# Inverse transform of a spectral convolution: rows in runs of eight, four strips of 32 stationary columns, and octets in two halves

## The chip, the core and the metric

The kernel runs on one core of one Trainium2 chip. The metric is the device time of one execution, in microseconds (us), with all inputs in the chip's memory at the start and the whole output there at the end. "Before" is the tuned kernel as it stood; three runs of it took 696.30, 698.58 and 698.97 us, median 698.58 us.

## What is computed

The input `x` has 16 images of 32 channels of 128x128 values. Two layers follow each other, each added to its own input:

```python
def _gn(v, G=32, eps=1e-05):            # 32 groups of 32 channels: each channel by itself
    ...
    return ((g - m) / jnp.sqrt(s + eps)).reshape(v.shape)

x = x + _L0_conv_ref(_gn(x), L0_conv_weight)                            # 9x9 filter per channel, edges repeated
x = x + _L1_conv_ref(_gn(x), L1_conv_weight_real, L1_conv_weight_imag)  # spectral layer

# the spectral layer
x_ft = jnp.fft.rfft2(x, norm='ortho')
x_crop = x_ft[:, :, :mx, :my]                                           # 32 x 32 modes
out_modes = jnp.einsum('bixy,ioxy->boxy', x_crop, w)                    # mixes channels, mode by mode
out_ft = out_ft.at[:, :, :mx, :my].set(out_modes)                       # zeros elsewhere
return jnp.fft.irfft2(out_ft, s=(Hv, Wv), norm='ortho')                 # the inverse: the stage that is changed
```

## The kernel before

The five engines run programs written out by hand, which meet at semaphores; no scheduler sets the order. The first stage (to about 440 us) goes through the images in steps of four channels: it filters, adds, stores the first layer's result `x1` to the output in DRAM, and takes the forward transform. The second stage (about 440 to 523 us) mixes the channels mode by mode (`mix`, L674) and turns the products (`turn`, L691) so that columns can be transformed.

The third stage is the inverse, and it alone is changed. Its unit of work is an **octet**: eight channels of one image, 512 KB of output, 64 octets in all (16 images of 4). An octet `t`, with `k` its place in the image, goes through these steps:

- `columns` (TensorE, L708): 8 matmuls of 128x128 into the bank `ps_c1[k % 2]`, two for each pair of channels.
- `octet` (ScalarE, L875) makes a rounded half-precision copy of it in `pcs`, and `lower` (VectorE, L1128) the rest that the rounding left, also in half precision.
- `rows` (TensorE, L719): the inverse along the other axis, 24 matmuls. The table `hinv` is the stationary operand and `pcs` the moving one. Partitions of `pcs` hold two channels; its 512 columns are four such pairs of 128. A stationary block holds 64 columns (two channels by 32 output rows), and two such blocks fill the upper and the lower 64 output partitions (`half`). The three terms (`n`) are high by high, high by low and low by high. Half of the matmuls go to the bank `ps_c2[0]`, half to `ps_c2[1]`.
- `even` (ScalarE, L880) scales the first bank into a slot of `ob`, `odd` (VectorE, L1134) the second. There are eight slots (`NS`).
- `add` (GpSimd, L514) issues one DMA per octet that adds the slot to what `x1` left in DRAM (`accum_op`). A slot is written again only when its DMA has landed (`s_os`).

With `RO = 4`, an output partition holds four rows of a channel, that is runs of 2 KB, and two such runs (`u`, two channels) per partition:

```python
return out.rearrange("b (t u c) (x r) w -> (b t) (c x) u (r w)", t=NOCT, u=2, r=RO)[t]
...
pool.dma_start(out_oct(t), obs[:, k, :, :], accum_op=ALU.add).then_inc(s_os[k], 16)
```

TensorE's order is `columns` of the next octet, then `rows` of this one, image after image: image 0 is written out, images 1 to 14 run in a loop whose body is one image (four octets, L753), and image 15 is written out again. At the start `placed` holds back octets whose turned products aren't in place yet.

Of the kernel before, what the change touches and what calls it, by code (L numbers as in the profile page):

```python
# [25 lines left out]
P = 128  # L26
KS = 9
R = KS // 2
MODES = 32
# [11 lines left out]
JB = P // KS  # L41
KB = JB * KS
NB = -(-P // JB)
RO = 4


def constants():
# [52 lines left out]
def build(nc, x, filt, w_re, w_im, tab32, tab16, tabb, out):  # L100

    with ExitStack() as ctx:
# [41 lines left out]
        wraw = wflat.rearrange("p (o r n) -> p o r n", o=C, r=2)  # L144
        wpairs = wall[:, 0:NCH * SLOT].bitcast(F16).rearrange("p (c t r n o) -> p c t r n o", c=NCH, t=2, r=2, o=CH)
        NS = 8
        ob = wall[:, 0:NS * OCT * W].rearrange("p (k u r w) -> p k r u w", k=NS, u=2, r=RO)
        obs = wall[:, 0:NS * OCT * W].rearrange("p (k u n) -> p k u n", k=NS, u=2)
        pcs = wall[:, NS * OCT * W:NS * OCT * W + 2 * 512].bitcast(F16).rearrange("p (k t n) -> p k t n", k=2, t=2)
        wmax = sb("wmax", [P, 1])  # L150
        wscale = sb("wscale", [P, 1])
# [174 lines left out]
            return x[b, t * OCT:(t + 1) * OCT].rearrange("c h w -> h c w")  # L326

        def out_oct(t):
            return out.rearrange("b (t u c) (x r) w -> (b t) (c x) u (r w)", t=NOCT, u=2, r=RO)[t]

        def steps(eng, step):

# [128 lines left out]
        @block.gpsimd  # L461
        def _(pool):
            pool.memset(avg[:, :], 1.0 / AVG).then_inc(s_const, 1)
            pool.memset(eps[:, 0:1], GN_EPS).then_inc(s_const, 1)
            pool.memset(eps[:, 1:2], GN_EPS * NPIX).then_inc(s_const, 1)
            pool.memset(squared[:, :], 0.0).then_inc(s_const, 1)
            pool.memset(own_1[:, :], 0.0).then_inc(s_const, 1)
            pool.memset(minus[:, :], -1.0).then_inc(s_z0, 1)
            pool.memset(zeros[:, :], 0.0).then_inc(s_z0, 1)
            pool.wait_ge(s_z0, 2)  # L470


            with pool.Fori(0, B - 1) as b:
                split(pool, b)


            pool.wait_ge(s_x1, NQ * (B - 1))
            pool.memset(xdiag.rearrange("p k t y r q b -> p (k t y r q b)"), 0.0).then_inc(s_d0, 1)
            pool.wait_ge(s_d0, 1)

            def fill(g, k):
                m = NK * g + k
                wait(pool, s_mx, m - 1)
                for q in (2, 3):
                    mine = slice(q * C, (q + 1) * C)
                    src = modes[mine, g, k, :, :, 1, :].rearrange("p t y b -> p (t y) b")
                    dst = xdiag[mine, k % 2, :, :, 0, q, :].rearrange("p t y b -> p (t y) b")
                    pool.tensor_tensor(dst, src, minus[mine, :].unsqueeze(2).broadcast_to([C, 2 * KYC, B]),
                                       ALU.mult).then_inc(s_xp, 1)

            modes_ready(pool, 0, 0)
            for k in range(NK):
                fill(0, k)
                if k == 1:
                    pool.wait_ge(s_xp, 4)
                    pool.wait_ge(s_mc, 2 * B)
                    last_half(pool, 1)
                    pool.wait_ge(s_ll[1], G // 2)
            with pool.Fori(1, G // 2) as g:
                for k in range(NK):  # L500
                    fill(g, k)
            modes_ready(pool, G // 2, 0)
            with pool.Fori(G // 2, G) as g:
                for k in range(NK):
                    fill(g, k)


            for i in range(4):
                pool.wait_ge(s_st[i], 16 * (NSTEP // 4))

            def add(t, k):
                pool.wait_ge(s_oe, t + 1)
                pool.wait_ge(s_oo, t + 1)
                pool.dma_start(out_oct(t), obs[:, k, :, :], accum_op=ALU.add).then_inc(s_os[k], 16)  # L514

            with pool.Fori(0, B * NOCT // NS) as u:
                for k in range(NS):
                    add(NS * u + k, k)
            for k in range(NS):
                pool.wait_ge(s_os[k], 16 * (B * NOCT // NS))  # L520

# [2 lines left out]
        def _(pe):  # L524
# [170 lines left out]
            for g in range(G):  # L695
                for k in range(NK):
                    mix(g, k)
                    if g:
                        turn(g - 1, 2 * k)
                        turn(g - 1, 2 * k + 1)  # L700
            def columns(b, k):
                t = NOCT * b + k
                wait(pe, s_cl, t - 1)
                for i in range(OCT // 2):
                    at = (k * (OCT // 2) + i) * P
                    lhs = ocols[:, bass.ds(b, 1), at:at + P].rearrange("p one n -> p (one n)")
                    for part in range(2):
                        mm = pe.matmul(ps_c1[k % 2][:, i * P:(i + 1) * P], lhs, gw[part], start=part == 0, stop=part == 1)  # L708
                mm.then_inc(s_c1, 1)

            def rows(t, k):
                pe.wait_ge(s_cl, t + 1)
                for i in range(2):
                    wait(pe, s_oo if i else s_oe, t - 1)
                    for r in range(2):
                        for n, (a, part) in enumerate(((0, 0), (1, 0), (0, 1))):
                            src = pcs[:, k % 2, part, :].rearrange("p (u s w) -> p s u w", u=2, s=2)
                            for half in range(2):
                                mm = pe.matmul(ps_c2[i][k % 2][half * 2 * MODES:(half + 1) * 2 * MODES, r * 2 * W:(r + 1) * 2 * W],  # L719
                                               hinv[a][:, 2 * i + r, :], src[:, half], start=n == 0, stop=n == 2)  # L720
                    mm.then_inc(s_c2, 1)

            def placed(blocks):
# [1 line left out]
                pe.wait_ge(s_oa, 8 * (G - 1) + (blocks + 1) // 2)  # L725
                pe.wait_ge(s_ov, blocks // 2)

            def image(b):
                for k in range(NOCT):
                    if k < NOCT - 1:  # L730
                        columns(b, k + 1)
                    elif exists(b + 1, B):
                        columns(b + 1, 0)
                    rows(NOCT * b + k, k)

            for i in range(6):
                turn(G - 1, i)
            placed(2)
            columns(0, 0)
            for i in range(6, 8):  # L740
                turn(G - 1, i)
            placed(4)
            columns(0, 1)
            placed(6)
            rows(0, 0)
            columns(0, 2)
            rows(1, 1)
            placed(8)
            columns(0, 3)
            rows(2, 2)  # L750
            columns(1, 0)
            rows(3, 3)
            with pe.Fori(1, B - 1) as b:  # L753
                image(b)
            image(B - 1)


        @block.scalar
        def _(act):
# [117 lines left out]
            def even(t, u, k):  # L877
                act.wait_ge(s_c2, 2 * t + 1)
                wait(act, s_os[k], 16 * u)
                act.activation(ob[:, k, 0:2, :, :], ps_c2[0][k % 2][:, :].rearrange("p (r u w) -> p r u w", r=2, u=2), ACT.Copy,  # L880
                               scale=wout[:, 0:1]).then_inc(s_oe, 1)

            def octets(u):
                for k in range(NS):
# [13 lines left out]
        def _(dve):  # L898
# [232 lines left out]
            def odd(t, u, k):  # L1131
                dve.wait_ge(s_c2, 2 * t + 2)
                wait(dve, s_os[k], 16 * u)
                dve.tensor_scalar(ob[:, k, 2:4, :, :], ps_c2[1][k % 2][:, :].rearrange("p (r u w) -> p r u w", r=2, u=2),  # L1134
                                  wout[:, 0:1], None, ALU.mult).then_inc(s_oo, 1)

            def octets(u):
                for k in range(NS):
# [30 lines left out]
```

## Time and profile before

| what | value |
|---|---|
| median of three runs | 698.58 us |
| the profiled execution's own time | 697.97 us |
| its span in the profile | 696.3 us (1.7 us less: what lies around the first and last instruction) |
| TensorE matmul, busy | 623.2 us (90%) |
| weight loads | 560.0 us (80%) |
| VectorE, ScalarE, GpSimd, busy | 527.4, 444.7, 248.8 us |
| TensorE's granted clock, mean | 0.967 |
| accumulating DMA queue (q0) | 33.56 MB in 17408 packets |

PE is TensorE's matmuls and PEld its weight loads, DVE is VectorE, ACT is ScalarE and POOL is GpSimd. Each line of a profile stands for instructions of one source line. A busy share over the whole span mixes the three stages; for this change only the last 173 us count, and in them the views by window, the waits and the chain that ended last. DMA shares are of 16 DMA engines, and a share over 100% means that packets overlap.

### The profile page before, as it was taken

The page shows a single profiled execution, that of the slowest core. Times are in us where ns is not written, and L with a number is a line of the kernel's source. Part 1 is how long each engine was busy: PE and PEld are TensorE (multiplying, and loading weights), DVE is VectorE, ACT ScalarE, POOL GpSimd, SP SyncE. Part 2 cuts the span into 40 slices and gives each one's busy share as a digit, 9 for nine tenths or more (in the row PEclk, how much of TensorE's full clock was granted, in tenths as well). Part 3 has the DMA queues.
Part 4 walks back from the last instruction along what each step waited for, and adds up shares of the span by engine and source line. Part 5 has one row for each costly group of instructions (what it writes and reads, how often), then busy time and mean ns, then how long its engine had stood idle before and what let it go on. Part 6 is the DMA issues. An engine that isn't in the chain of part 4 may idle for free.

```text
span 696.3 us, 21441 instructions
## 1 busy us (share of the span) xinstructions
PE 623.2 (90%) x7539; PEld 560.0 (80%) x7539; DVE 527.4 (76%) x1317; ACT 444.7 (64%) x1026; POOL 248.8 (36%) x449
## 2 busy tenths in 40 slices
PE   5999999999999999999999998479999999888850
PEld 3698988989999999999999997268888887777740
DVE  5488999997998988998998765588876765555540
ACT  3865765755877887787787574269996664444430
POOL 0000412421431541540451342765634554444440
PEclk9999999999999999999999999569999999999995
DMA  9299999856655665655655332000007999999999
GB/s 249 75 268 248 263 245 250 228 147 171 176 159 161 173 174 153 174 161 169 172 158 164 115 98 78 5 3 4 4 5 116 205 206 206 206 206 207 206 206 166
DMA packets 161094, 111.08 MB, mean 160 GB/s; under 512 B 5001, under 2 KB 144393, under 8 KB 161033
## 3 DMA queue, kind: packets, MB, share of 16 engines
q1 hardware_dynamic: 143625, 76.70, 40.1%
q0 software_dynamic: 17408, 33.56, 26.6%
q8 instruction: 39, 0.64, 0.4%
q14 instruction: 22, 0.18, 0.1%
HBM read 43.13 MB, written 67.11 MB: 158 GB/s over the span
## 4 chain that ended last, share of the span: by engine, by line
PE 61%; DMA 15%; DVE 14%; ACT 3%; issue 3%; SPq 1%; POOL 0%; POOLq 0%; DVEq 0%; ACTq 0%
PE bank L589 14%; PE bank L607 14%; DMA out_dram<-wall 13%; PE bank L628 13%; PE bank L719 5%; PE bank L553 5%; PE bank L674 3%; DVE arena L1086 3%; PE bank L708 2%; DVE wall L1060 2%; ACT arena L771 2%; DVE stat_x L944 2%; DVE arena L1088 2%; DVE arena L1020 1%; DVE stat L1025 1%
## 5 line engine op out<-in xcount | busy, mean ns | idle before, releaser
L794 ACT ACTIVATE arena<-bank,bias_x,rstd_x 128x128 f32<-128x128 f32 x512 | 193.3, 462 | 85.1 <-PE bank L589 82.6
L589 PE MATMUL bank<-arena 128*128 128x128 f32 x1024 | 141.9, 282 | 0.9 <-ACT arena L771 0.9
L607 PE MATMUL bank<-arena 128*128 128x128 f32 x1024 | 135.4, 275 | 0.8 <-ACT arena L794 0.8
L628 PE MATMUL bank<-t,arena 128*128 128x64 f32 x1024 | 129.7, 270 | 0.8 <-ACT arena L786 0.6
L628 PEld LDWEIGHTS bank<-t,arena 128*128 128x128 f32 x1024 | 124.5, 192 | 2.4 <-issue 1.3
L589 PEld LDWEIGHTS bank<-arena 128*128 128x128 f32 x1024 | 124.5, 192 | 1.8 <-ACT arena L771 1.0
L607 PEld LDWEIGHTS bank<-arena 128*128 128x128 f32 x1024 | 124.6, 192 | 1.0 <-ACT arena L794 1.0
L1020 DVE TENSOR_TENSOR arena<-arena,bank 128x512 f32<-128x512 f32 x128 | 87.4, 682 | 36.4 <-PE bank L607 35.0
L365 POOL TENSOR_TENSOR mstage<-mstage,dc 32x1 f32<-32x1 f32 x15 | 2.7, 182 | 303.3 <-ACT mstage L827 303.3
L719 PE MATMUL bank<-wall,t 128*64 128x256 f16 x1536 | 96.0, 275 | 15.1 <-DVE wall L1128 15.1
L514 POOL DMA_DIRECT2D out_dram<-wall x64 | 77.1, 1205 | 84.1 <-DVE wall L1134 78.2
L1025 DVE BATCH_NORM_STATS2 stat<-arena 128x6 f32<-128x256 f32 x256 | 98.1, 424 | 4.4
L719 PEld LDWEIGHTS bank<-wall,t 128*64 128x64 f16 x1536 | 79.0, 110 | 22.0 <-DVE wall L1128 15.1
L944 DVE BATCH_NORM_STATS2 stat_x<-arena 128x6 f32<-128x256 f32 x256 | 94.0, 417 | 2.3 <-DMA arena<-in_x_dram 2.3
L880 ACT ACTIVATE wall<-bank,wout 128x512 f32<-128x512 f32 x64 | 44.1, 689 | 58.7 <-DMA out_dram<-wall 55.1
L1134 DVE TENSOR_SCALAR wall<-bank,wout 128x512 f32<-128x512 f32 x64 | 48.1, 752 | 29.0 <-DMA out_dram<-wall 26.8
L1128 DVE SCALAR_TENSOR_TENSOR wall<-bank,wall 128x512 f16<-128x512 f32 x64 | 44.3, 692 | 31.1 <-ACT wall L875 31.1
L674 PE MATMUL bank<-wall,arena 128*128 128x32 f16 x1536 | 44.4, 179 | 19.0 <-DVE arena L1086 16.0
L786 ACT COPY arena<-bank 128x256 f32<-128x256 f32 x128 | 48.3, 378 | 19.2 <-PE bank L628 19.2
L674 PEld LDWEIGHTS bank<-wall,arena 128*128 128x128 f16 x1536 | 41.2, 98 | 23.0 <-DVE arena L1086 9.5
L382 POOL TENSOR_TENSOR modes<-mstage,zeros 128x64 f32 x120 | 50.5, 575 | 5.2 <-POOL mstage L372 5.2
L386 POOL TENSOR_TENSOR modes<-mstage,modes 128x64 f32 x120 | 49.1, 489 | 5.5 <-POOL modes L382 5.5
(109 smaller groups left out, 704.2 us busy)
## 6 DMA issues: line engine op xcount, KB each, us to landing
arena<-in_x_dram SPq DMA_DIRECT2D x64, 512.0 KB, 4.3
out_dram<-arena SPq DMA_DIRECT2D x128, 256.0 KB, 2.5
out_dram<-wall POOLq DMA_DIRECT2D x64, 512.0 KB, 18.8
wall<-in_w_real_dram SPq DMA_DIRECT2D x16, 256.0 KB, 4.1
wall<-in_w_imag_dram SPq DMA_DIRECT2D x16, 256.0 KB, 4.4
arena<-in_tables_band_dram SPq DMA_DIRECT2D x1, 711.0 KB, 5.2
t<-in_tables_dram SPq DMA_DIRECT2D x1, 256.0 KB, 6.0
t<-in_tables_dram SPq DMA_DIRECT2D x1, 176.0 KB, 2.4
```

The source lines that it names most:

```text
L382: eng.tensor_tensor(high, src, zeros[:, 0:2 * MODES].rearrange("p (k y r) -> p k y r", k=NK, r=2), ALU.subtract).then_inc(s_mh, 1)
L386: eng.tensor_tensor(low, src, high, ALU.subtract).then_inc(s_ml, 1)
L514: pool.dma_start(out_oct(t), obs[:, k, :, :], accum_op=ALU.add).then_inc(s_os[k], 16)
L589: mm = pe.matmul(ps_1[j % 2][:, q * P:(q + 1) * P], xs[:, e, c, :], tband[:, 0, c, :], start=True, stop=True)
L607: mm = pe.matmul(ps_2[k][:, q * W:(q + 1) * W], v[:, k, q, :], tband[:, 1, Q * jk + q, :], start=True, stop=True)
L628: mm = pe.matmul(ps_f1[:, q * 2 * MODES:(q + 1) * 2 * MODES], x1[:, (j - FL) % 4, q, :], fh, start=True, stop=True)
L674: mm = pe.matmul(ps_mix[k][:, y * C:(y + 1) * C], lhs, wpairs[:, :, wp, t, g * MODES + k * KYC + y, :], start=i == 0, stop=i == len(terms) ...
L719: mm = pe.matmul(ps_c2[i][k % 2][half * 2 * MODES:(half + 1) * 2 * MODES, r * 2 * W:(r + 1) * 2 * W], hinv[a][:, 2 * i + r, :], src[:, hal ...
L794: ac = act.activation(v[:, j % 2, q, :], ps_1[j % 2][:, q * P:(q + 1) * P], ACT.Identity, bias=bias_x[:, e, c:c + 1], scale=rstd_x[:, e, c ...
L944: dve.bn_stats(stat_x[:, c // 2, :], xs[:, e, c:c + 2, :].rearrange("p c w -> p w c")).then_inc(s_bnx, 1)
L1020: dve.tensor_tensor(x1[:, slot, :, :].rearrange("p q w -> p (q w)"), xs[:, ej, Q * jj:Q * jj + Q, :].rearrange("p q w -> p (q w)"), ps_2[k ...
L1025: dve.bn_stats(stat_1[:, ej, (Q * jj + q) // 2, :], x1[:, slot, q:q + 2, :].rearrange("p q w -> p w q")).then_inc(s_bn1, 1)
```

## The change

`RO` goes from 4 to 8. A partition then holds eight rows of one channel: one run of 4 KB instead of two of 2 KB. A stationary block has 32 columns (two channels by 16 output rows), and four of them, one for each pair of channels, fill the four strips of 32 output partitions; the moving operand is 128 columns instead of 256. So `rows` has 96 matmuls of 128 columns for each octet, where it had 24 of 256. The copies of `even` and `odd` become contiguous.

The order of octets changes too: the first two octets of all images, then the last two of all. TensorE's loop body is two octets, and there are two loops, one for each half; GpSimd has two loops as well and computes the octet's place from the loop's number. VectorE's and ScalarE's programs keep their loops.

```diff
-RO = 4
+RO = 8
...
-        ob = wall[:, 0:NS * OCT * W].rearrange("p (k u r w) -> p k r u w", k=NS, u=2, r=RO)
-        obs = wall[:, 0:NS * OCT * W].rearrange("p (k u n) -> p k u n", k=NS, u=2)
+        ob = wall[:, 0:NS * OCT * W].rearrange("p (k n) -> p k n", k=NS)
...
-            return out.rearrange("b (t u c) (x r) w -> (b t) (c x) u (r w)", t=NOCT, u=2, r=RO)[t]
+            return out.rearrange("b (t c) (x r) w -> (b t) (c x) (r w)", t=NOCT, r=RO)[t]
...
-            def add(t, k):
+            def add(t, at, k):
                 pool.wait_ge(s_oe, t + 1)
                 pool.wait_ge(s_oo, t + 1)
-                pool.dma_start(out_oct(t), obs[:, k, :, :], accum_op=ALU.add).then_inc(s_os[k], 16)
-
-            with pool.Fori(0, B * NOCT // NS) as u:
-                for k in range(NS):
-                    add(NS * u + k, k)
+                pool.dma_start(out_oct(at), ob[:, k, :], accum_op=ALU.add).then_inc(s_os[k], 16)
+
+            for h in range(2):
+                with pool.Fori(0, B * NOCT // 2 // NS) as u:
+                    for k in range(NS):
+                        add(B * NOCT // 2 * h + NS * u + k, NOCT * (NS // 2 * u + k // 2) + 2 * h + k % 2, k)
...
-                    for r in range(2):
+                    for r in range(RO // 2):
                         for n, (a, part) in enumerate(((0, 0), (1, 0), (0, 1))):
-                            src = pcs[:, k % 2, part, :].rearrange("p (u s w) -> p s u w", u=2, s=2)
-                            for half in range(2):
-                                mm = pe.matmul(ps_c2[i][k % 2][half * 2 * MODES:(half + 1) * 2 * MODES, r * 2 * W:(r + 1) * 2 * W],
-                                               hinv[a][:, 2 * i + r, :], src[:, half], start=n == 0, stop=n == 2)
+                            for pair in range(OCT // 2):
+                                mm = pe.matmul(ps_c2[i][k % 2][pair * C:(pair + 1) * C, r * W:(r + 1) * W],
+                                               hinv[a][:, i * RO // 2 + r, :], pcs[:, k % 2, part, pair * W:(pair + 1) * W],
+                                               start=n == 0, stop=n == 2)
...
-            def image(b):
-                for k in range(NOCT):
-                    if k < NOCT - 1:
-                        columns(b, k + 1)
-                    elif exists(b + 1, B):
-                        columns(b + 1, 0)
-                    rows(NOCT * b + k, k)
+            def octet_pair(b, h, after):
+                t = B * NOCT // 2 * h + 2 * b
+                for k in range(2):
+                    rows(t + k, k)
+                    if after:
+                        columns(after[0], after[1], k)
...
-            columns(0, 1)
-            placed(6)
-            rows(0, 0)
...
-            with pe.Fori(1, B - 1) as b:
-                image(b)
-            image(B - 1)
+            columns(0, 0, 1)
+            for h in range(2):
+                if h == 0:
+                    octet_pair(0, 0, (1, 0))
+                with pe.Fori(1 - h, B - 1) as b:
+                    octet_pair(b, h, (b + 1, h))
+                if h == 0:
+                    placed(8)
+                octet_pair(B - 1, h, (0, 1) if h == 0 else None)
...
-                act.activation(ob[:, k, 0:2, :, :], ps_c2[0][k % 2][:, :].rearrange("p (r u w) -> p r u w", r=2, u=2), ACT.Copy,
-                               scale=wout[:, 0:1]).then_inc(s_oe, 1)
+                act.activation(ob[:, k, 0:512], ps_c2[0][k % 2][:, :], ACT.Copy, scale=wout[:, 0:1]).then_inc(s_oe, 1)
```

TensorE at the start of the third stage, before (bank0 and bank1 are `ps_c1`, bank2 to bank5 `ps_c2`; L708 is `columns`, L719 `rows`):

```order
L691 MATMUL bank7<-t16,arena 64x128 x8
L708 MATMUL bank1<-t16,arena 128x128 x8
L719 MATMUL bank2<-wall,t16 64x256 x12
L719 MATMUL bank4<-wall,t16 64x256 x12
L708 MATMUL bank0<-t16,arena 128x128 x8
L719 MATMUL bank3<-wall,t16 64x256 x12
L719 MATMUL bank5<-wall,t16 64x256 x12
```

Each `rows` follows the `columns` of a later octet, in two banks of twelve matmuls. The same place now (L718 is `rows`):

```order
L691 MATMUL bank7<-t16,arena 64x128 x8
L708 MATMUL bank1<-t16,arena 128x128 x8
L718 MATMUL bank2<-wall,t16 32x128 x48
L718 MATMUL bank4<-wall,t16 32x128 x48
L708 MATMUL bank0<-t16,arena 128x128 x8
L718 MATMUL bank3<-wall,t16 32x128 x48
L718 MATMUL bank5<-wall,t16 32x128 x48
```

`columns` and `rows` alternate as before, `columns` two octets ahead behind each `rows`; only the number and the shape of the matmuls of `rows` differ.

GpSimd at the head of its loop over the octets, before (L514 issues the DMA):

```order
L516 UNCONDITIONAL_BRANCH
L516 ISA
L514 ISA
L514 DMA out_dram<-wall 128x2x512
L512 REGISTER_ALU
```

Eight such DMAs stand in one pass of the loop. The same place now (L513 issues it):

```order
L516 UNCONDITIONAL_BRANCH
L516 ISA
L513 ISA
L513 DMA out_dram<-wall 128x1024
L511 REGISTER_ALU
```

One DMA per octet stays, and the loop stands there twice; each of the 128 partitions of a DMA now carries one run of 1024 values instead of two of 512.

## Rows read from the trace of the kernel before

**Rows 1.** The page's 40 slices of the span, in tenths
```profile
DMA  9299999856655665655655332000007999999999
GB/s 249 75 268 248 263 245 250 228 147 171 176 159 161 173 174 153 174 161 169 172 158 164 115 98 78 5 3 4 4 5 116 205 206 206 206 206 207 206 206 166
```
**Rows 2.** The chain that ended last, 600 to 697 us (start, length, what)
```profile
633.61 0.76 DVE wall L1134
...
635.07 18.87 DMA out_dram<-wall
...
653.96 0.77 DVE wall L1134
```
**Rows 3.** The waits, 520 to 697 us (total us, times, longest us)
```profile
POOL out_dram L514 <- DVE wall L1134: 78.2, 60, 10.8
ACT wall L880 <- DMA out_dram<-wall: 55.1, 41, 1.9
DVE wall L1134 <- DMA out_dram<-wall: 26.8, 40, 1.8
```
**Rows 4.** The chain that ended last, 519 to 540 us
```profile
522.68 0.70 DVE wall L1128
...
523.52 1.50 PE bank L719 x24
525.02 0.65 PE bank L708 x8
525.67 1.43 PE bank L719 x24
```
**Rows 5.** DMA, 545 to 665 us: accumulating packets of 2 KB
```profile
DMA packets 12837, 24.73 MB, mean 206 GB/s; under 512 B 761, under 2 KB 761, under 8 KB 12837
...
q0 software_dynamic: 12837, 24.73, 112.8%
```
**Rows 6.** DMA, 250 to 350 us: plain loads and stores
```profile
DMA packets 33210, 16.62 MB, mean 166 GB/s; under 512 B 752, under 2 KB 33210, under 8 KB 33210
...
q1 hardware_dynamic: 33210, 16.62, 59.1%
```
**Rows 7.** DMA, 3.9 to 5.5 us: one plain load with long runs
```profile
DMA packets 88, 0.50 MB, mean 313 GB/s; under 512 B 0, under 2 KB 0, under 8 KB 88
...
q1 hardware_dynamic: 88, 0.50, 85.3%
```
**Rows 8.** Timeline of PE, 508.1 to 510.6 us (start, length)
```profile
508.78 1.37 PE L674 MATMUL bank<-wall,arena 128*128 128x32 f16 x48
510.08 0.64 PE L691 MATMUL bank<-t,arena 128*64 128x128 f16 x16
```
**Rows 9.** Source L691, TensorE (duration ns min/median/max, first and last start)
```profile
L691 PE MATMUL bank<-t,arena x512: 219/219/316, 461.2 to 522.4; 128*64 128x128 f16 x171
```
**Rows 10.** The page's costliest groups
```profile
L514 POOL DMA_DIRECT2D out_dram<-wall x64 | 77.1, 1205 | 84.1 <-DVE wall L1134 78.2
...
L880 ACT ACTIVATE wall<-bank,wout 128x512 f32<-128x512 f32 x64 | 44.1, 689 | 58.7 <-DMA out_dram<-wall 55.1
L1134 DVE TENSOR_SCALAR wall<-bank,wout 128x512 f32<-128x512 f32 x64 | 48.1, 752 | 29.0 <-DMA out_dram<-wall 26.8
...
L674 PE MATMUL bank<-wall,arena 128*128 128x32 f16 x1536 | 44.4, 179 | 19.0 <-DVE arena L1086 16.0
```
**Rows 11.** TensorE's sequencer around one `rows`: sources L92 and L708, 622.8 to 623.2 us
```profile
L92 PEldq ALU_OP  x1: 32/32/32, 622.9 to 622.9; - x1
...
L708 PEldq FUSED_REGOPS  x1: 46/46/46, 623.1 to 623.1; - x1
```
**Rows 12.** The page's queue of instruction fetches; the same, 530 to 540 us
```profile
q8 instruction: 39, 0.64, 0.4%
...
q8 instruction: 1, 0.02, 0.6%
```
**Rows 13.** Source L514: from DMA issue to landing
```profile
DMA to landing us min/median/max: 6.4/18.8/18.9
```

More of the change, by code:

```diff
@@ L700, in _, with columns @@
                         turn(g - 1, 2 * k + 1)
-            def columns(b, k):
-                t = NOCT * b + k
+            def columns(b, h, k):
+                t = B * NOCT // 2 * h + 2 * b + k
                 wait(pe, s_cl, t - 1)
                 for i in range(OCT // 2):
-                    at = (k * (OCT // 2) + i) * P
+                    at = ((2 * h + k) * (OCT // 2) + i) * P
                     lhs = ocols[:, bass.ds(b, 1), at:at + P].rearrange("p one n -> p (one n)")
@@ L738, in _ @@
             placed(2)
-            columns(0, 0)
+            columns(0, 0, 0)
             for i in range(6, 8):
@@ L742, in _ @@
             placed(4)
-            columns(0, 1)
-            placed(6)
-            rows(0, 0)
[L746 to L752, printed above, removed]
-            with pe.Fori(1, B - 1) as b:
-                image(b)
-            image(B - 1)
+            columns(0, 0, 1)
[7 more added lines that the diff above has]
+                octet_pair(B - 1, h, (0, 1) if h == 0 else None)
         @block.scalar
@@ L1133, in odd @@
                 wait(dve, s_os[k], 16 * u)
-                dve.tensor_scalar(ob[:, k, 2:4, :, :], ps_c2[1][k % 2][:, :].rearrange("p (r u w) -> p r u w", r=2, u=2),
-                                  wout[:, 0:1], None, ALU.mult).then_inc(s_oo, 1)
+                dve.tensor_scalar(ob[:, k, 512:1024], ps_c2[1][k % 2][:, :], wout[:, 0:1], None, ALU.mult).then_inc(s_oo, 1)
             def octets(u):
```

## The prediction

> **What bounds the kernel now.** I read the slices first: from 523 us to the end the 16 DMA engines are full and move a steady 205 to 207 GB/s, while the stages ahead of it look quite different [rows 1]. Only this last stage is changed, so only its bound matters. The chain that ended last shows what the bound is. In steady state it consists of DMA: the copy of one octet starts at 633.61 us, its DMA is under way for 18.87 us, and the copy that was waiting for the slot starts at 653.96 us [rows 2]. That is 20.35 us around eight slots, 2.544 us for each octet, and 64 x 2.544 = 162.8 us of the stage's 173. The waits agree: ScalarE's copy waited 55.1 us and VectorE's 26.8 us for the accumulating DMAs, and GpSimd's 78.2 us on VectorE is the same wait passed on [rows 3].
>
> TensorE isn't the bound. Where nothing held it, at the start of the stage, an octet took it 0.65 us for `columns` and 1.43 us for `rows`, 2.08 us in all [rows 4]. So the DMA has 0.46 us per octet over TensorE, and no gain in this stage can be larger than that before TensorE takes over. VectorE's two steps take 0.70 and 0.75 us [rows 4, 10], and GpSimd needs 1.20 us to issue a DMA [rows 10]: all well below 2.5.
>
> **Part one: 4 KB runs instead of 2 KB.** In 120 us the accumulating queue moved 24.73 MB, that is 12,076 packets of 2 KB (the other 761 are tiny) [rows 5]. With 16 engines, a packet comes every 16 x 120 / 12,076 = 159.0 ns on each. An octet is 16 of these per engine, 2.544 us, just the period of the chain. The change makes it 8 packets of 4 KB. The bytes stay; what goes is eight times the part of a packet's cost that doesn't depend on its bytes. The trace has no accumulating packet of another size, so I bound that part.
>
> The nearest rows are plain packets of two sizes. Those of 512 B took 0.591 x 16 x 100 us / 32,458 = 29.1 ns [rows 6], those of 5.7 KB took 0.853 x 16 x 1.6 us / 88 = 248 ns [rows 7]. The line through both has 42.3 ns for each KB (of 1,000 B) and 7.4 ns that are fixed. By that slope 2 KB cost 87 ns once and 173 ns twice; the accumulating packet, which has to bring in what it adds to as well as what it adds, is at 159 ns near the double. So nearly all of it goes by bytes, and I take the plain packet's 7.4 ns as its fixed part: a 4 KB packet costs 2 x 159.0 - 7.4 = 310.6 ns, an octet 8 x 310.6 = 2.485 us, 59 ns less than now; over 63 intervals **3.7 us less**. The lower end is no fixed part: nothing gained. At the upper end the packet's bytes cost as much as a plain packet's, 87 ns, and 72 ns are fixed. A 4 KB packet would then take 246 ns and an octet 1.97 us, below TensorE's 2.08 us, which would take over: 63 x 0.464 = 29 us less. I stay near the lower part, since 159 is nearer to twice the plain price than to once.
>
> **Part two: 96 matmuls of 128 columns instead of 24 of 256.** Now 24 pairs of a weight load and a matmul pass in 1.43 us. What counts is whether four strips run side by side. The row nearest to it is `turn`, with 64 stationary columns, 128 moving ones and two strips: 16 matmuls in 0.64 us, of which the last takes 0.219 [rows 8, 9], so (0.64 - 0.22) / 15 = 28 ns for one and 56 ns for a pair. Two strips do run side by side there, weight loads included. If four do, each group of four takes the same 56 to 60 ns (four loads of 32 columns replace two of 64), and `rows` takes 24 x 56 to 60 ns = 1.34 to 1.43 us. TensorE stays near 2.08 us per octet, 0.4 us under the DMA's 2.485: cost 0. The cover ends at (2.485 - 0.65 - 0.1) / 24 = 72 ns per group, with 0.1 us for the changes between the two kinds of matmul.
>
> TensorE's sequencer must hand out 208 instructions per octet instead of 64. In the row around one `rows` it came past all of its 48 instructions between 622.9 and 623.1 us [rows 11], some 4 to 6 ns each; 208 of these are 0.8 to 1.3 us, below 2.485. Cost 0.
>
> **Part three: loops and straight code.** TensorE's program for the stage grows: five pairs of octets with 208 matmuls each, where twelve octets with 32 stood. That is 650 more matmuls and as many weight loads, for which I estimate some five more fetches of code, of the kind of which the whole run has 39; one of them fell into the full DMA stretch at 530 to 540 us [rows 12]. It takes one engine of 16 for about 0.6% x 16 x 10 = 1 us, and the last engine ends the octet. If they fall on different engines, 0 to 1 us; I take **0.5 us more**. The loop body of 208 matmuls is about as long as that of the first stage (192 and some), in which no fetch is seen in 100 us [rows 6], so I expect none within a loop.
>
> **Edits without cost.** The new order of octets moves no wait: `columns` still runs two octets ahead, and the `placed(6)` that goes from the start was passed while TensorE waited for VectorE's 0.70 us before the first `rows` [rows 4]. Contiguous copies on ScalarE and VectorE can only be faster than 0.69 and 0.75 us [rows 10], hidden behind the DMA. GpSimd's issue has half as many runs to describe; it may fall under 1.2 us, which shows once, at the first octet: 0 to 0.3 us, left out. The DMAs of later octets queue as now, issued up to 18.9 us ahead of their landing [rows 13].
>
> **Sum.** The profiled execution took 697.97 us, 0.6 below the median of the three runs, 698.58. 697.97 - 3.7 + 0.5 = 694.8; I say **695 us**.
>
> **Rivals.**
>
> *More of a packet is fixed.* With 20 to 72 ns fixed per packet the octet falls by 0.16 us up to the 0.46 that TensorE allows, and the time to 688 down to 669. For it: rows 6 and 7 are different traffic, read and written by other queues. Against it: 159 ns is close to two plain passes. Chance 0.10.
>
> *Nothing in a packet is fixed.* The period stays 2.544 us and the time 698 to 699 us. The Trainium skill, "DMA: Bandwidth & Descriptors", section Specifications, has transfers at line rate from 512 B up, by which 2 KB has nothing to gain and this case would hold. The trace disagrees for plain packets: 17.6 GB/s per engine at 512 B and 22.9 at 5.7 KB, worked out from rows 6 and 7. Chance 0.10.
>
> *Slower: four strips don't run side by side.* `mix` has matmuls of only 32 moving columns, and 48 of them still took 1.37 us, (1.37 - 0.18) / 47 = 25.3 ns each with their weight loads [rows 8, 10]. If 25.3 ns holds for matmuls in different strips too, `rows` takes 96 x 25.3 = 2.43 us, the octet 3.08, and TensorE ends the stage: from the first `rows` at 523.5 us [rows 4] 64 x 3.08 = 197 us, some 8 us for the last copy, issue and landing [rows 10, 13], and the 1.7 us between span and time: 730 us. If strips run only two by two, a group takes 112 ns and the time goes to about 747. It decides from 72 ns per group, 18 ns per matmul. The Trainium skill, "TensorE: Matmul & The Clock Gate", section "Wait — 56ns, not 53.3ns?", says that the distance from start to start never falls below about 25 ns, however few columns; by that rule this case holds. Against it: `turn`'s 28 ns are no floor but half of what 128 columns take in each strip, and 25.3 ns is seen only where all matmuls use the whole array. Chance 0.12.
>
> *Slower: the loop doesn't stay with TensorE.* The body of 208 matmuls passes in 4.2 us for two octets and has 2 x 2.485 = 4.97 us. If every pass fetched its code again and waited 0.9 to 1.1 us for it (39 fetches take 0.4% of 16 x 696 us, 1.1 us each [rows 12]), 29 passes would lose 0.1 to 0.4 us each, and the fetches would take DMA time as well: 698 to 708 us. Against it: the first stage's loop. Chance 0.08.
>
> **How the numbers follow.** The forecast has 0.60, and its own range is 692 to 699 us (fixed part of 0 to 12 ns, fetches of 0 to 1 us). About 0.5% is what a measurement of this kernel can tell from no change: 3.5 us, from 698.58 down to 695.1 and up to 702.1. The forecast lies on the lower bound, so half of its chance is "faster" and half "same". Faster: 0.30 + 0.10 = 0.40. Same: 0.30 + 0.10 and 0.01 of the loop's case = 0.41. Slower: 0.12 + 0.07 = 0.19. The range leaves out the slow strips (0.12) and the larger part of the large fixed part (0.08 below 686), and reaches over the loop's case: 686 to 708 us.
>
> **What would show it.** Right: q0 with 8,192 packets of 4 KB, about 311 ns apart, octets 2.485 us apart around the eight slots, `rows` at 1.3 to 1.5 us for 96 matmuls and TensorE still waiting. A period of 2.54 us refutes the fixed part, one of 2.3 or less says that it is larger. If the chain of the third stage runs along TensorE instead of the DMA, the strips (96 matmuls in 2.3 us and more) or fetches within the loop are to blame, and the forecast is wrong.

## The result and the profile after

The changed kernel takes 700.61 us, the one before 695.92 us on the same chip (medians of 17 runs each). The ratio is **1.0066, 95% interval 1.0047 to 1.0084**: about 4.6 us slower, where the prediction had 695 us and gave "slower" 0.19. The profiled executions differ by as much: 702.53 us with a span of 700.9 after, 697.97 and 696.3 before.

The lines that answer to [rows 1] and to [rows 5] show that the part meant to change did: the DMA engines are as full as before, and move more when they are.

The page of the changed kernel, slices of the span:

```profile
DMA  9299999765655655664665322000007999999997
GB/s 248 71 295 254 253 246 254 209 170 152 178 165 166 179 156 159 171 173 142 173 174 156 107 91 61 5 3 5 4 4 126 199 211 210 211 186 208 211 211 148
```

DMA of the changed kernel, 640 to 680 us:

```profile
DMA packets 2313, 8.43 MB, mean 211 GB/s; under 512 B 256, under 2 KB 256, under 8 KB 2313
...
q0 software_dynamic: 2313, 8.43, 106.4%
```

2,313 less the 256 tiny ones are 2,057 packets of 4 KB, one in 16 x 40 us / 2,057 = 311 ns on each engine, and an octet 8 x 311 = 2.49 us. The prediction had 310.6 ns and 2.485 us. But the slices have a dent that [rows 1] doesn't have, 186 GB/s where the two halves meet, and the windows further down show a deeper one at the start of the stage. The chain that ended last shows who is late there. Around both dents it runs along TensorE, and TensorE waits for nothing that the profile names.

The chain of the changed kernel, two pieces, 525 to 542 and 595 to 617 us (L718 is `rows`, L708 `columns`):

```profile
525.58 0.68 issue
526.26 0.57 PE bank L718 x27
...
527.49 1.40 PE bank L718 x92
528.88 3.67 issue
532.55 0.30 PE bank L718 x4
532.85 1.01 PE bank L708 x8
...
540.06 1.45 PE bank L718 x96
541.52 0.65 PE bank L708 x8
...
595.76 0.50 PE bank L718 x28
596.26 4.09 issue
600.36 2.00 PE bank L718 x68
602.36 1.00 PE bank L708 x8
603.36 0.83 PE bank L718 x50
604.20 2.24 issue
...
610.50 1.98 issue
```

The stalls stand in the middle of a `rows`: 28 of its 96 matmuls, then 4.09 us of nothing, then 68. No semaphore is waited for between two matmuls of one bank. Behind the stalls the same instructions are slower, `columns` 1.00 us instead of 0.65. The waits of the whole stage say the same; compare [rows 3], where copies waited for DMAs.

The waits of the changed kernel, 520 to 701 us (total us, times, longest us):

```profile
ACT wall L870 <- PE bank L708: 55.4, 63, 4.9
...
DVE wall L1128 <- PE bank L718: 26.7, 37, 5.3
PEld bank L718 <- issue: 18.0, 27, 4.3
...
PE bank L718 <- issue: 12.7, 5, 4.1
```

The five waits of the matmuls are the five of the chain, 0.68 + 3.67 + 4.09 + 2.24 + 1.98 = 12.7 us. The instruction queue shows what stands beside them.

DMA of the changed kernel: 515 to 535 us, 535 to 597 us (q0 alone, no fetch), 597 to 617 us:

```profile
q8 instruction: 4, 0.07, 1.3%
...
q0 software_dynamic: 3364, 12.28, 104.2%
...
q8 instruction: 4, 0.07, 1.2%
```

Four fetches of code around the first stalls, none for 62 us in the loop, four around the others. The loops are two octets long, so TensorE goes through code that it hasn't met before at these two places: the first pair and the first pass of the first loop, then the last pair of the first half and the first pass of the second loop.

The last pair of the second half is a third such place, but TensorE doesn't stall there, and from 617 to 680 us q8 fetches nothing. An estimate fits: four fetches of some 246 matmuls and weight loads (a figure worked out below) are 984; from the stall at 596.26 us to the end of the loop's first pass TensorE uses 568, and the last pair has 384, 952 together. So its code may have come with theirs; no run shows it.

What the stalls cost shows in the windows (us, busy times and counts of five engines, granted clock, DMA share, GB/s).

The changed kernel:

```profile
522.00:540.00 18.00, 13.46 (x525) 11.81 (x523) 7.78 (x12) 6.42 (x11) 3.63 (x4) 0.81 0.59 94
540.00:555.00 15.00, 14.93 (x729) 13.52 (x728) 10.13 (x15) 9.00 (x14) 6.02 (x7) 1.00 1.05 191
555.00:595.00 40.00, 39.84 (x1969) 36.13 (x1968) 26.77 (x38) 24.27 (x38) 16.05 (x19) 1.00 1.06 210
595.00:640.00 45.00, 36.16 (x1538) 32.16 (x1534) 21.13 (x31) 18.79 (x31) 12.49 (x15) 0.89 1.05 200
```

The kernel before:

```profile
522.00:540.00 18.00, 17.71 (x280) 15.47 (x280) 12.38 (x19) 11.37 (x18) 8.34 (x7) 1.00 0.71 117
```

From 522 to 540 us the DMAs moved 18 x (117 - 94) = 414 KB less than before, 2.0 us at 211 GB/s; from 540 to 555 15 x (211 - 191) = 300 KB, 1.4 us; from 595 to 640 45 x (211 - 200) = 495 KB, 2.3 us. That is 5.7 us lost against the forecast's flow (against the kernel before in the first window). TensorE was granted 0.81 and 0.89 of its clock in the two windows with stalls, that is parts of them at 1.2 GHz, and 1.00, 2.4 GHz, in both between them. By the chain, eight octets (524.48 to 540.06 and 595.76 to 617.38 us) take 37.2 us where eight of 2.10 us take 16.8. So TensorE loses some 20 us: 12.7 in the stalls, the rest in matmuls that pass more slowly behind them. No run takes the lower clock apart from the stalls.

One more line has grown, at the very end: GpSimd's drain, its last instruction, which starts when the last octet has landed (duration ns min/median/max, start us).

The changed kernel:

```profile
L102 POOLq DRAIN  x1: 3132/3132/3132, 697.5 to 697.5; - x1
```

The kernel before:

```profile
L102 POOLq DRAIN  x1: 1176/1176/1176, 694.9 to 694.9; - x1
```

So of the 4.6 us between the spans, 2.6 are there when the last octet lands and 1.96 come behind it. But the two executions don't enter the stage at the same time, as the matmuls of `rows` show (duration ns, first and last start us).

The changed kernel:

```profile
L718 PE MATMUL bank<-wall,t x6144: 216/219/314, 522.3 to 678.9; 128*32 128x128 f16 x199
```

The kernel before:

```profile
L719 PE MATMUL bank<-wall,t x1536: 269/273/297, 523.5 to 672.5; 128*64 128x256 f16 x192
```

From the first `rows` to the drain the changed kernel takes 697.5 - 522.3 = 175.2 us, the one before 694.9 - 523.5 = 171.4. The stage is 3.8 us longer and the drain 1.96, and the earlier start takes 1.2 off: 4.6. The forecast's 3.7 us less would have made it 167.7 us, so the stage lost 7.5 us. The windows show fewer, 5.7, as their first one starts at 522 us in both kernels, whose stages start 1.2 us apart. Against the sum of the prediction (694.8) the profiled execution has 7.7 us more: 7.0 in the stage (7.5 less the 0.5 forecast) and 2.0 in the drain, less the 1.2, make 7.8.

### The profile page after: what moved, and what is told of

Its sections match the earlier page's. It is cut to its first block, busy times and chain, and to the rows that moved or that the text cites. A ratio compares the mean times of both kernels' runs of the same rounds, so it can differ in the third digit from the quotient of the medians.

```text
span 700.9 us, 30714 instructions
## 1 busy us (share of the span) xinstructions
PE 632.1 (90%) x12147; PEld 573.6 (82%) x12147; DVE 527.1 (75%) x1317; ACT 448.7 (64%) x1026; POOL 227.1 (32%) x449
## 4 chain that ended last, share of the span: by engine, by line
PE 77%; DVE 12%; issue 4%; ACT 3%; DMA 1%; POOL 0%; SPq 0%; POOLq 0%; DVEq 0%; ACTq 0%
PE bank L589 15%; PE bank L607 15%; PE bank L718 14%; PE bank L628 14%; PE bank L708 6%; PE bank L553 5%; PE bank L674 3%; DVE arena L1080 3%; ACT arena L766 2%; DVE wall L1054 2%; DVE arena L1082 2%; DVE stat_x L938 1%; DVE arena L1014 1%; DVE stat L1019 1%; PE bank L563 1%
## 5 line engine op out<-in xcount | busy, mean ns | idle before, releaser
L718 PE MATMUL bank<-wall,t 128*32 128x128 f16 x6144 | 103.4, 225 | 14.3 <-issue 12.7
L718 PEld LDWEIGHTS bank<-wall,t 128*32 128x32 f16 x6144 | 91.1, 100 | 21.8 <-issue 18.0
L513 POOL DMA_DIRECT2D out_dram<-wall x64 | 55.5, 868 | 111.3 <-DVE wall L1128 108.7
L870 ACT ACTIVATE wall<-bank 128x512 f16<-128x512 f32 x64 | 38.2, 598 | 55.5 <-PE bank L708 55.4
L1122 DVE SCALAR_TENSOR_TENSOR wall<-bank,wall 128x512 f16<-128x512 f32 x64 | 44.3, 692 | 37.2 <-ACT wall L870 37.2
L674 PE MATMUL bank<-wall,arena 128*128 128x32 f16 x1536 | 44.3, 179 | 18.6 <-DVE arena L1080 15.6
```

The costliest lines, as they stand in the source:

```text
L513: pool.dma_start(out_oct(at), ob[:, k, :], accum_op=ALU.add).then_inc(s_os[k], 16)
L674: mm = pe.matmul(ps_mix[k][:, y * C:(y + 1) * C], lhs, wpairs[:, :, wp, t, g * MODES + k * KYC + y, :], start=i == 0, stop=i == len(terms) ...
L718: mm = pe.matmul(ps_c2[i][k % 2][pair * C:(pair + 1) * C, r * W:(r + 1) * W], hinv[a][:, i * RO // 2 + r, :], pcs[:, k % 2, part, pair * W ...
```

## The experiments

**Theory A**: TensorE runs out of code wherever it passes code for the first time, since 208 matmuls and weight loads per octet use it up faster than it comes. **Rival B**: the new order or the two loops. **Rival C**: a fetch holds TensorE up for 2 to 4 us whatever else the DMA engines do. **Rival D**: the 96 matmuls are slower by themselves, or the joint between the halves is. Ratios are to the kernel before on the same chip.

### The change in its parts

`order_only` has the change's order and loops with the runs and matmuls of before:

```diff
-RO = 8
+RO = 4
```

(with the layouts and `rows` of before).

> The new order of octets and the loops of two octets alone, with the old 24 matmuls of 256 columns and runs of 2 KB. Theory A (TensorE runs out of code: the straight code of 208 matmuls per pair of octets is fetched too slowly while the accumulating DMAs fill the engines): a pair is only 64 matmuls here, so no stall of 2 us or more, ratio to before 0.998 to 1.003. Rival B (writing the output in two passes over the images costs DMA time): ratio 1.008 to 1.012, with accumulating packets slower than 159 ns apart.

1.0006 (0.9986 to 1.0025), no wait of TensorE for issue above 0.7 us. The order and the second loop cost nothing: B falls.

`runs4k_24mm` adds the 4 KB runs to that and keeps 24 matmuls on stationary blocks of 64 columns (rows of the output then stand in other places):

```diff
-                pool.dma_start(out_oct(at), obs[:, k, :, :], accum_op=ALU.add).then_inc(s_os[k], 16)
+                pool.dma_start(out_oct(at), ob[:, k, :], accum_op=ALU.add).then_inc(s_os[k], 16)
```

> The change with runs of 4 KB, but with the old 24 matmuls of 64 stationary and 256 moving columns; the rows come out in the wrong places of the output, as the 96 matmuls that would place them are left out. Theory A: octets 2.485 us apart and no long stall of TensorE, ratio 0.993 to 0.997. Rival B (the order) or a rival by which runs of 4 KB themselves cause the loss: ratio 1.004 to 1.010.

0.9975 (0.9958 to 0.9992): faster, by 1.7 us, at the small end of what was expected. The flow is the expected one, 211 GB/s from 555 to 640 us, and the last octet lands 3.5 us earlier than before (drain from 691.4 instead of 694.9 us). But the drain behind it takes 3.13 us here too, and 2 of the 3.5 us go there. From its first `rows` (524.0 us) to the drain are 167.4 us, 4.0 less than before, where 3.7 were forecast.

`mm96_2k` is the change with the runs of before, 96 matmuls in a 2 KB layout (here too, rows stand in other places):

```diff
-                pool.dma_start(out_oct(at), ob[:, k, :], accum_op=ALU.add).then_inc(s_os[k], 16)
+                pool.dma_start(out_oct(at), obs[:, k, :, :], accum_op=ALU.add).then_inc(s_os[k], 16)
```

> The change with its 96 matmuls per octet, but added to the output in runs of 2 KB as before, so rows come out in the wrong places of the output. Theory A: the stalls of TensorE stay and the gain of the long runs is gone: octets 2.544 us apart, ratio 1.009 to 1.014. If the loss came from the long runs, ratio 0.998 to 1.003.

1.0029 (1.0005 to 1.0053): less than theory A expected, and at the top of the range put for a loss from the long runs. The ratio alone would speak against theory A; the profile decides. The stalls are there with 2 KB runs (five waits of the matmuls for issue, 9.3 us in all, the longest 3.3), so the long runs aren't what makes them. They do go with the long drain, which is 1.17 us here and 3.13 in the change. The rest stays partly open: from the first `rows` to the drain this kernel has 173.9 us, 2.5 more than before, `runs4k_24mm` 4.0 less and the change 3.8 more, so the parts don't add up. The stalls are shorter here (12.7 us in the change), and a further reason is argued, not shown: how much of a stall reaches the end depends on the lead in finished octets. TensorE gains 2.54 - 2.1 us per octet on the DMAs here, 2.49 - 2.1 in the change, and ahead of the second stalls an issued DMA landed up to 18.6 us later here, up to 16.1 in the change (18.8 with all slots filled, [rows 13]). No run varied the lead alone.

`no_dma` is the change without the accumulating DMAs and the waits for their slots, so that the inverse isn't added to the output:

```diff
-                pool.dma_start(out_oct(at), ob[:, k, :], accum_op=ALU.add).then_inc(s_os[k], 16)
...
-                wait(act, s_os[k], 16 * u)
...
-                wait(dve, s_os[k], 16 * u)
```

> The change without its accumulating DMAs and the waits for their slots: the second layer's result isn't added to the output. Only the third stage of the profile counts. Theory A, with a full DMA as the cause of slow fetches: TensorE's stalls within straight code fall from 2 to 4 us each to under 1 us each, fetches there come some 2.5 us apart instead of 6, and the stage takes about 64 x 2.08 = 133 us plus some us. Rival C (a fetch takes 6 us whatever the DMAs do): stalls of 2 to 4 us stay in the same three places.

The stalls stay at the same places and are about half as long. The chain of this kernel, 521 to 597 us (L706 is `rows`):

```profile
521.83 0.91 issue
...
525.36 1.76 issue
...
588.62 1.15 issue
...
592.38 0.90 issue
...
595.89 1.23 issue
```

The three of the second place are 3.8 and 3.5 us apart, where those of the change are 7.9 and 6.3. So neither statement held as it stood: code alone comes too slowly for this kernel, and DMAs that fill the engines make it slower still. C falls as put; theory A keeps its mechanism, with a floor that I hadn't expected.

### How much code, and how fast it is used

`straight_24mm` is the kernel before with its loop of images written out:

```diff
-            with pe.Fori(1, B - 1) as b:
+            for b in range(1, B - 1):
                 image(b)
```

> The kernel before with images 1 to 14 written out instead of looped; 64 matmuls and weight loads per octet, so a 16 KB fetch lasts four octets, 10.2 us, and comes within 6.1 us. Theory A (the supply is what counts: TensorE waits only where it uses code faster than it comes): some 14 more fetches, no stall of 1 us or more after 540 us that moves the end, 0.999 to 1.005 of the kernel before (each fetch takes one DMA engine for about 1 us). Rival E (each fetch stops TensorE for 2 to 4 us, however slowly it uses its code): 14 stalls, of which 0.46 us per octet is covered, 5 to 30 us more, 1.007 to 1.045.

1.0012 (0.9994 to 1.0030), as theory A had it; rival E falls. Its windows, DMA and waits, 540 to 640 us:

```profile
540.00:640.00 100.00, 89.84 (x1356) 76.84 (x1352) 60.34 (x85) 50.59 (x84) 50.22 (x42) 1.00 1.13 206
...
q8 instruction: 11, 0.18, 0.6%
...
PEld bank L708 <- issue: 8.5, 43, 0.2
```

Eleven fetches in 100 us, and the longest wait for issue is 0.2 us. New code alone doesn't stop TensorE; what counts is the pace. Here 2,708 matmuls and weight loads pass with 11 fetches, 246 for each, one fetch in 9.1 us. An octet of the change has 208, 0.85 of a fetch, and at 2.49 us an octet would need one every 2.9 us; the stalls show one in 6 to 8 us beside full DMA engines and one in 3.6 without. The Trainium skill, "Advanced Engine Details and Errata", section "ISA Cache", has lines of 16 KB with 256 instructions; the 246 agree if a few instructions of other kinds lie among them.

`peel4` writes out four pairs ahead of the second loop instead of none:

```diff
-                if h == 0:
-                    octet_pair(0, 0, (1, 0))
-                with pe.Fori(1 - h, B - 1) as b:
+                for b in range(1 if h == 0 else 4):
+                    octet_pair(b, h, (b + 1, h))
+                with pe.Fori(4 if h else 1, B - 1) as b:
```

> The change with four pairs of the second half written out ahead of its loop, so that six pairs in a row (12 octets) are passed for the first time instead of two. Theory A: each of the 8 more octets takes 208 instructions, 0.81 of a 16 KB fetch of 4 to 6 us, so 3.3 to 4.9 us instead of 2.485: 6 to 19 us more than the change, I take 8 to 16; 1.018 to 1.030 of the kernel before; stalls of 1 to 4 us repeat through the whole 12 octets. Rival D (the loss sits at the joint between the two halves, in the wait or the order, not in fetching): same as the change, 1.004 to 1.009.

1.0227 (1.0204 to 1.0249): slower by 1.6% of the kernel before than the change is, some 11 us, in the middle of what theory A expected. The stalls of its chain, 593 to 632 us:

```profile
593.01 3.34 issue
...
600.88 1.38 issue
...
606.22 2.23 issue
...
612.78 1.68 issue
...
624.46 1.81 issue
...
628.89 2.73 issue
```

The stalls go on as long as the new code does. D falls: nothing but new code was added at the joint.

`image_loop` has the change's runs and matmuls in the order of before, with a loop body of four octets:

```diff
-                with pe.Fori(1 - h, B - 1) as b:
-                    octet_pair(b, h, (b + 1, h))
...
+            with pe.Fori(1, B - 1) as b:
+                image(b)
+            image(B - 1)
```

> Runs of 4 KB and 96 matmuls, in the order of octets of the kernel before, with its loop body of one image: 832 matmuls and weight loads, 53 KB of code by 16 KB for 256 instructions, where the change has 416 (27 KB). If a body of 53 KB doesn't stay with TensorE, each of the 14 passes fetches it again, 3.25 fetches of 4.5 to 6 us for four octets that need 9.94 us: 5 to 10 us more per pass, 70 to 140 us in all, 1.10 to 1.20 of the kernel before. If it stays, three images (12 octets) are passed for the first time where the change has 10 octets: 1.005 to 1.015. Theory A takes both; it says that the loss sits where q8 fetches. The rival that the two loops of the change cause the loss expects no loss here: 0.994 to 0.999.

1.0112 (1.0089 to 1.0136). Images 0, 1 (first pass) and 15 are new code, and the long stalls stand there (3.66 us at 539.7, 4.12 at 675.3). From 550 to 670 us no fetch is seen and the DMAs move 206 GB/s, so the body of 832 matmuls and weight loads, 54 KB at 246 for 16 KB, stays. The two loops of the change are no cause: without them the loss is larger. The Trainium skill, "Advanced Engine Details and Errata", section "ISA Cache", gives TensorE 128 KB for code, which agrees. Its line "Only 2 cache lines!", 32 KB at 16 KB each, doesn't hold for TensorE here.

`one_loop` removes the first stretch of written-out code and the joint: a table layout in which pairs of octets are numbered through, and one loop of 31 pairs.

```diff
-                with pe.Fori(1 - h, B - 1) as b:
-                    octet_pair(b, h, (b + 1, h))
...
+            placed(8)
+            with pe.Fori(0, 2 * B - 1) as at2:
+                octet_pair(at2, True)
+            octet_pair(2 * B - 1, False)
```

> The change with one loop of 31 pairs of octets for TensorE instead of a written-out first pair and two loops; only the loop's body and the last pair are code that TensorE passes for the first time. Theory A (TensorE waits for its code wherever it goes through code for the first time: 16 KB last 256 instructions, and while the accumulating DMAs are full the next 16 KB come only every 6 us): no stall of TensorE between 540 and 680 us, octets 2.485 us apart there, the losses at the start of the stage about halved; time 0.994 to 0.999 of the kernel before. Rival D (96 matmuls of 32 columns are slower by themselves, wherever they stand): long intervals between octets all through the loop, 1.005 and more.

0.9960 (0.9943 to 0.9977), faster than both kernels. Its windows answer to those of the change above:

```profile
522.00:540.00 18.00, 16.14 (x752) 14.51 (x748) 11.13 (x18) 10.01 (x16) 5.33 (x6) 1.00 0.65 117
...
595.00:640.00 45.00, 41.48 (x2023) 37.29 (x2014) 27.28 (x38) 22.44 (x38) 16.40 (x19) 1.00 1.07 211
```

From 540 to 640 us no wait of TensorE for issue is over 0.2 us. What stays on its chain are two short stalls in the first pass, 0.45 us at 523.9 and 0.43 us at 527.5; that is less than half of the change's 4.35 us there, and why this first pass gets by with so little, no run shows. From the first `rows` (524.3 us) to the drain (691.6) are 167.3 us, as with the 24 matmuls of `runs4k_24mm`. The matmuls are those of the change, so D falls a second time, and part two costs nothing in a loop.

### The drain at the end

`sp_end` is `one_loop` with the last waits on SyncE:

```diff
-            for k in range(NS):
-                pool.wait_ge(s_os[k], 16 * (B * NOCT // NS))
...
+            for k in range(NS):
+                sp.wait_ge(s_os[k], 16 * (B * NOCT // NS))
```

> The kernel with one loop, and the eight waits for the last DMAs moved from GpSimd to SyncE, so that GpSimd comes to its end when it has issued the last DMA. In the traces GpSimd's last instruction, a drain, starts only when the last octet has landed and takes 1.18 us with 2 KB runs, 3.13 us with 4 KB runs. Theory F (the drain doesn't need the last DMAs and lies on the path only because GpSimd waits first): it ends beside the DMAs, the span ends 0.5 us or less after the last landing instead of 3.6 us: 3 us less than with one loop, 0.990 to 0.994 of the kernel before. Rival G (the drain waits for the DMAs themselves): 0.994 to 0.998 as with one loop.

0.9969 (0.9948 to 0.9990). F falls, and the ratio lies in G's range. The drain now starts early and ends as late:

```profile
L102 POOLq DRAIN  x1: 20883/20883/20883, 671.5 to 671.5; - x1
...
L102 SPq COMPARE_BRANCH  x1: 38/38/38, 689.8 to 689.8; - x1
```

SyncE has seen the last landing by 689.8 us, the drain ends at 671.5 + 20.9 = 692.4. So 2.6 us of it come behind the DMAs even when it starts 18 us ahead of their end.

What sets its length was tried in three ways on `one_loop`: the last octet in two DMAs, every octet in two, and two octets in one.

```diff
+                    for c in (0, 512):
+                        pool.dma_start(out_oct(at)[:, c:c + 512], ob[:, k, c:c + 512], accum_op=ALU.add).then_inc(s_os[k], 16)
```

(`last_split` for the last octet, `all_split` for every one)

```diff
+                pool.dma_start(out_pair(at2), ob[:, k:k + 2, :], accum_op=ALU.add).then_inc(s_os[k], 16)
```

(`pair_dma`)

> The kernel with one loop, the last octet added by two DMAs of 128 runs of 2 KB instead of one of 128 runs of 4 KB. If the last DMA's runs set the length of GpSimd's drain: 1.2 us instead of 3.13. If what went before sets it: 3.1 us.

> The kernel with one loop, every octet added by two DMAs of 128 runs of 2 KB. If the length of the runs sets the drain: 1.2 us; if the number of descriptors of a DMA does (128 here and in the change, 256 before): 3 us or more. The octets come 2.54 to 2.56 us apart, as with the 2 KB runs of before, TensorE without stalls after 540 us: about 4 us more than with one loop, 0.998 to 1.003 of the kernel before.

> The kernel with one loop, in which GpSimd, after the first two octets, adds two octets with one DMA: again 256 runs in each DMA as in the kernel before, but of 4 KB. If the number of runs of a DMA (or the number of DMAs left behind) sets GpSimd's drain at the end: near 1.2 us instead of 3.13, and the time 2 us under the one with one loop, 0.991 to 0.996 of the kernel before. If the runs of 4 KB themselves set it: 3.1 us and more, 0.994 to 0.999. The octets still come 2.485 us apart on average.

The drain took 3.21 us with `last_split`, 2.68 with `all_split` (2 KB runs throughout) and 2.69 with `pair_dma` (256 runs in each DMA, half as many DMAs); in `no_dma` it took 0.82. Runs of 2 KB in two DMAs shorten it by 0.45 us, not to the 1.18 of before. So neither the last DMA, nor the length of the runs, nor the number of runs or of DMAs explains it alone. One DMA of 128 runs of 4 KB per octet goes with 3.13 us and the DMAs of before with 1.18 in the profile of every kernel that has either throughout and starts its drain behind the last landing; **why stays open**.

Single times were 695.25 us for `last_split` and 699.78 for `all_split` (one run each, the latter above what was expected). `pair_dma` came to 0.9996 (0.9976 to 1.0016), outside both ranges. Its flow from 560 to 660 us was that of `one_loop` (212 and 211 GB/s) and its profiled span 0.5 us shorter (694.5 for 695.0). But its stage starts 1.6 us earlier (first `rows` at 522.7 us, in `one_loop` at 524.3) and takes 168.9 us to the drain instead of 167.3: from 522 to 540 us its DMAs move 111 GB/s instead of 117. That is 1.1 us more with the shorter drain; the medians, relative to before, differ by some 2.5, and where the rest comes from stays open.

## Why the prediction was wrong

- **Part one, the packets: right in its size.** 311 ns a packet and 2.49 us an octet, for 310.6 and 2.485, and a stage 4.0 us shorter in `runs4k_24mm`, for 3.7. The rivals with more and with nothing fixed fell. What the part had no term for is the drain: 1.96 us more in the change and in `runs4k_24mm`, more than half of the 3.7 us gained.
- **Part two, four strips: right.** 96 matmuls pass in 1.45 us (the prediction had 1.34 to 1.43, and a cover up to 1.73), 15 ns each, with `columns` 2.10 us per octet, below the DMA's 2.49. The Trainium skill, "TensorE: Matmul & The Clock Gate", section "Wait — 56ns, not 53.3ns?", has about 25 ns as the least distance from start to start; the row has 15 ns between matmuls of four strips, so the measurement decides, and the rival of 730 us fell with it. The sequencer kept up, as forecast, once the code was there.
- **Part three, the step that failed.** The prediction says of a fetch: "It takes one engine of 16 for about 0.6% x 16 x 10 = 1 us, and the last engine ends the octet", and takes 0.5 us for all. The number of fetches was right (five more: 44 for 39), and nothing speaks against what they take from the DMA engines: `straight_24mm` has ten more than before between 515 and 640 us (14 for 4) and ran at 1.0012. But that is not what a fetch costs. TensorE waits for it when it has used up the code in hand: 12.7 us of stalls, a lower granted clock behind them, and 7.5 us in the stage instead of 0.5. The prediction counted the instructions, 208 for 64, and held them against the sequencer's pace; it didn't hold them against the pace at which code comes. Its sign of being wrong came, a chain along TensorE, but with neither of the causes that it named for that, slow strips or fetches within the loop.
- **Fetches within the loop: none, as forecast.** The rival of fetching again in every pass fell; what cost time was code passed for the first time, each loop's first pass and the pair ahead of it. (The first stage's loop body, to which the prediction compares, is two images, 384 matmuls and some, not 192; the comparison holds the more.)
- **Edits without cost.** The order cost nothing (`order_only`). The issue on GpSimd fell to 868 ns from 1,205 and changed nothing at the end.

The trace of before could have shown the step. Its second stage is code passed for the first time, with the DMA engines nearly idle:

The kernel before, 440 to 515 us, windows and DMA:

```profile
440.00:515.00 75.00, 56.34 (x1857) 51.73 (x1856) 63.97 (x195) 56.29 (x114) 46.70 (x73) 0.84 0.02 4
...
q8 instruction: 16, 0.26, 1.5%
```

That is 3,713 matmuls and weight loads with 16 fetches, one in 4.7 us; from 480 to 515 us, with TensorE busy 90% of the time, there are 8, one in 4.4 us. The written-out octets of the change ask for one in 2.9 us, beside full DMA engines. Ten octets of such code, used faster than any that this stage saw supplied, should have raised a rival of some microseconds.

## What to carry to other kernels

When an edit multiplies an engine's instructions, count the stretches that it passes for the first time (written-out first and last passes, and a loop's first pass), and hold the instructions per us there against the fastest use of new code that the trace shows, not only against the sequencer. Short instructions belong in a loop from the first pass on: `one_loop` has the same matmuls as the change and is 1% faster. Price the engine's wait for a transfer apart from the transfer's share of the DMA engines, and look behind the last landing: an end that grows by 2 us is as large as many a gain.

## What the runs showed of the hardware that was not expected

- Code reaches TensorE at a limited pace: stalls 3.5 and 3.8 us apart with idle DMA engines, 6.3 and 7.9 us with full ones, for about 246 matmuls and weight loads a fetch.
- A loop body of 832 matmuls and weight loads stays with TensorE: no fetch in 120 us.
- GpSimd's drain at the end takes 1.18 us with DMAs of 128x2 runs of 2 KB, 2.68 to 3.21 us in the other forms tried, and 0.82 us without such DMAs. When it starts 18 us ahead of the last landing, it still ends 2.6 us behind it.
- Matmuls on four strips of 32 columns start 15 ns apart on average, weight loads included.
